# Adjacency aggregation and attention on eight cores: the two halves of a chunk turned and summed one after the other from round 4 on

**Trace summary.** One profiled execution on the slowest core, in us unless ns is written; L12 is line 12 of the kernel. 1 busy time (PEld: TensorE's weight loads), 2 busy tenths in 40 slices (PEclk: granted clock), 3 DMA queues, 4 the chain that ended last, 5 costly groups with the idle time before them and its releaser, 6 DMA issues.

```text
span 157.7 us, 2742 instructions; the slowest of 8 cores (153.7 to 157.7 us)
## 1 busy us (share of the span) xinstructions
PE 117.0 (74%) x905; PEld 101.9 (65%) x905; DVE 119.2 (76%) x303; ACT 65.5 (42%) x187; POOL 58.4 (37%) x68
## 2 busy tenths in 40 slices
PE   0093439996898287859599599999989799995800
PEld 0092339985777266747479387988979699984700
DVE  5157256979999898979875688895978788927692
ACT  3000074999400031364533735754282525646411
POOL 4000000200480188898855075968325041211012
PEclk9998555599999559999959879999999999999965
DMA  3799999799179999999999999999999930000002
GB/s 44 256 318 303 321 363 326 212 314 301 48 226 289 297 313 323 323 334 315 319 309 356 330 328 316 354 338 312 347 319 349 347 148 0 4 0 0 0 0 69
DMA packets 5928, 38.54 MB, mean 244 GB/s; under 512 B 871, under 2 KB 1384, under 8 KB 2024
## 3 DMA queue, kind: packets, MB, share of 16 engines
q0 software_dynamic: 3456, 27.07, 52.2%
q1 hardware_dynamic: 2016, 10.68, 21.6%
q10 hardware_dynamic: 434, 0.53, 1.2%
HBM read 40.04 MB, written 0.26 MB: 256 GB/s over the span
## 4 chain that ended last, share of the span: by engine, by line
DMA 32%; PE 23%; DVE 17%; issue 14%; POOL 6%; ACT 4%; SPq 2%; ACTq 1%; POOLq 0%; DVEq 0%
DMA arena<-rec_rest,index 26%; PE ps L729 8%; DMA arena<-xt 6%; PE ps L624 5%; PE ps L747 3%; DVE weights L932 3%; DVE own L878 3%; PE ps L635 3%; POOL arena L415 2%; PE ps L715 2%; POOL arena L417 2%; DVE a L1018 2%; SPq L354 2%; DVE reach L885 1%; PE ps L702 1%
## 5 line engine op out<-in xcount | busy, mean ns | idle before, releaser
L729 PE MATMUL ps<-xparts,a01t 128*128 128x257 f16 x384 | 51.3, 284 | 2.3 <-ACT a01t L539 2.3
L729 PEld LDWEIGHTS ps<-xparts,a01t 128*128 128x128 fp8e5 x384 | 38.9, 102 | 9.0 <-issue 2.7
L427 POOL TENSOR_TENSOR rstd<-vare,minus_half 128x1 f32<-128x1 f32 x16 | 17.6, 1105 | 37.5 <-DVE vare L1000 37.5
L539 ACT ACTIVATE a01t<-ps 128x512 f32<-128x512 f32 x24 | 13.9, 597 | 32.1 <-PE ps L715 31.9
L624 PE MATMUL ps<-w0t_sb,arena 128*128 128x128 f32 x64 | 14.0, 408 | 12.5 <-DMA arena<-xt 7.6
L715 PE MATMUL ps<-ident,a 128*128 128x128 f32 x96 | 15.2, 291 | 10.1 <-DVE a L1018 6.8
L624 PEld LDWEIGHTS ps<-w0t_sb,arena 128*128 128x128 f32 x64 | 13.2, 314 | 12.9 <-issue 12.9
L715 PEld LDWEIGHTS ps<-ident,a 128*128 128x128 f32 x96 | 11.2, 147 | 12.5 <-DVE a L1018 8.6
L635 PE MATMUL ps<-xparts,own 128*128 128x257 f16 x128 | 15.6, 280 | 1.6 <-DVE own L878 1.6
L635 PEld LDWEIGHTS ps<-xparts,own 128*128 128x128 fp8e5 x128 | 12.5, 100 | 4.0 <-DVE own L878 2.0
L502 ACT ACTIVATE a<-arena 128x512 int8<-128x512 int32 x21 | 13.0, 622 | 2.6 <-issue 2.5
(11 more groups left out here) (135 smaller groups left out, 206.3 us busy)
## 6 DMA issues: line engine op xcount, KB each, us to landing
arena<-own_t SPq DMA_DIRECT2D x8, 1024.0 KB, 13.7
arena<-xt SPq DMA_DIRECT2D x4, 512.0 KB, 8.1
x_own_sb<-x_own ACTq DMA_DIRECT2D x1, 256.0 KB, 9.2
w_all_sb<-w_all ACTq DMA_DIRECT2D x1, 129.0 KB, 9.1
out<-arena SPq DMA_DIRECT2D x1, 128.0 KB, 1.7
out<-arena ACTq DMA_DIRECT2D x1, 128.0 KB, 2.0
arena<-rec_first,index POOLq DMA_INDIRECT x6, 24.0
arena<-rec_rest,index POOLq DMA_INDIRECT x6, 25.7
```

Source lines behind the costliest of these rows:

```text
L427: nc.gpsimd.tensor_tensor(rstd[:, c % OT:c % OT + 1], vare[:, c % OT:c % OT + 1], minus_half[:, 0:1], ALU.pow).then_inc(rstd_ready, 1)
L539: nc.scalar.activation(a01t[:, k % 2, half * N // 8:(half + 1) * N // 8].bitcast(F32), ps[:, 2 + half, :], ACT.Copy).then_inc(copied, 1)
L729: mm = nc.tensor.matmul(ps[:, 4 + k % 2, 0:XW], a01t_tiles[:, k % 2, q, :, b], xparts[:, q * NB + b, :], start=(q == 0 and b == 0), stop=( ...
```

**Starting point.**

| what | value |
|---|---|
| median of 3 runs | 159.98 us |
| the profiled execution, its own time / span of its slowest core (core 6) | 159.49 us / 157.7 us |
| spans of the 8 cores | 153.7 to 157.7 us |
| busy on core 6: TensorE matmuls, VectorE, ScalarE, GpSimd | 117.0, 119.2, 65.5, 58.4 us |
| TensorE on L729 (sums) / L715 (turns) / L747 (attention) | 51.3 / 15.2 / 12.1 us |
| the chain that ended last: DMA / TensorE / VectorE / issue | 32% / 23% / 17% / 14% |

**Reference program.**

```python
def reference(x, adj, W0, b0, W1, a):
    m = (adj == 1).astype(x.dtype)
    agg = (m @ x) / m.sum(axis=1, keepdims=True)
    x = _layernorm(x + agg @ W0.T + b0)

    Wh = x @ W1
    f1, f2 = Wh @ a[:128, 0], Wh @ a[128:, 0]
    e = leaky_relu(f1[:, None] + f2[None, :], 0.2)
    e = where(adj > 0, e, -9e15)
    x = _layernorm(x + elu(softmax(e, axis=1) @ Wh))
    return x
```

**Patch.** From round 4 on, TensorE turns the first half, does the attention of all but the last ready tile, sums the first half, turns the second half, does the attention of the last ready tile, and sums the second half. The chain of the earlier tile moves from behind groups 1 and 3 to behind groups 4 and 6 of the eight groups of matmuls (its transpose and its projection). The four own tiles are attended one round earlier. ScalarE copies the first half ahead of the weights of its round, and the second half behind them. For the very last tile VectorE's product of the first columns waits for its own weights only, and no longer for ScalarE's weights of the other columns.

```diff
+LATE_CHAIN_AT = ((4, 6),)
+HALVES_FROM = 4
-OWN_FRONT = FIRST_SCORES + 2
+OWN_FRONT = FIRST_SCORES + 1
...
-            def front(k):
+            def front(k, half):
-                for half, copied in enumerate((copied_first, copied_last)):
+                for copied in ((copied_first, copied_last)[half],):
...
             def round_of(r, count, n):
                 last = OT + count - 1
+                if r < count:
+                    front(r, 0)
                 for c in there(scores_of(r), count):
                     excess(c, pieces(c, last)[-1])
                 if r < count:
-                    front(r)
+                    front(r, 1)
...
-            def turn(k, between):
-                for half in range(2):
+            def turn(k, halves=(0, 1)):
+                for half in halves:
...
-                    if half == 0:
-                        between()
...
-            def aggregate(k):
-                chains = list(zip(chains_of(k), CHAIN_AT))
-                if k >= 2:
+            def aggregate(k, halves=(0, 1)):
+                chains = list(zip(chains_of(k), CHAIN_AT if len(halves) == 2 else LATE_CHAIN_AT))
+                if k >= 2 and halves[0] == 0:
                     pe.wait_ge(summed, OT + k - 1)
-                for half in range(2):
+                for half in halves:
...
             def attend(c, first, last):
                 pe.wait_ge(prob_ready, c + 1)
+                if c == last:
+                    pe.wait_ge(wh_copied, c + 1)
...
             def round_of(r, count, n):
                 first = 0
-                def attend_own():
-                    for c in own_tiles(r):
-                        attend(c, first, OT + count - 1)
+                last = OT + count - 1
+                if HALVES_FROM <= r < count:
+                    fill = own_tiles(r) + [c for c in there(scores_of(r - 1), count) if c >= OT]
+                    turn(r, (0,))
+                    for c in fill[:-1]:
+                        attend(c, first, last)
+                    aggregate(r, (0,))
+                    turn(r, (1,))
+                    for c in fill[-1:]:
+                        attend(c, first, last)
+                    aggregate(r, (1,))
+                    return
                 if r < count:
-                    turn(r, attend_own)
+                    turn(r)
...
                 nc.vector.tensor_scalar(weight[:, c % 2, cols], e1_rows[:, cols], e2[:, c:c + 1], e2a[:, c:c + 1],
-                                        ALU.mult, ALU.max).then_inc(weight_ready, 1)
+                                        ALU.mult, ALU.max).then_inc(weighed_end, 1)
...
                     first, second = pieces(c, last)
                     weigh(c, first)
-                    dve.wait_ge(weight_ready, c + 2)
+                    dve.wait_ge(weighed_end, 1)
                     nc.vector.tensor_tensor(prob_of(c)[:, first], weight[:, c % 2, first], mask[:, c, first],
                                             ALU.mult).then_inc(prob_ready, 1)
+                    dve.wait_ge(weight_ready, c + 1)
                     masked(c, second, prob_end_ready)
```

More of the change, by code:

```diff
@@ L268, in build @@
         f2a_ready = sem("f2a_ready")
+        weighed_end = sem("weighed_end")
         ends_ready, far_ready, far_turned, top_ready, wide_known = (
```

**Outcome.** New time over old: 1.0122, so slower.

The changed kernel took 162.32 us (median of 13 runs, 160.85 to 164.27) against 160.83 us for the kernel before in the same rounds; the ratio is 1.0122 with a 95% interval of 1.009 to 1.0154. Some executions fall into a slower state, and the ratio is taken from the others alone, so it is not the quotient of the two medians. The changed kernel is slower, by more than the noise: about 2 us by the ratio.

The account below looks back on a forecast made before the run. Gathers set the pace of rounds 7 to 9, so work behind chunk 9's second half counts. Round 11 ends 0.7 us earlier, last sums start 0.6 later, last product gives -0.4: 0.2 slower, 160.2 us, range 158.0 to 161.6.

Parts of the forecast that it names:

- 2.7 us of work: Rounds 4 to 9: one attention tile (0.9 us) and the first half's sums (1.8) no longer stand behind round 9's second half.
- two waits of 0.94 us: Rounds 10 and 11: nothing stands between the first half's turn and its sums, so TensorE waits 0.94 us each, 1.9 together.
- a gain of 0.7 us at the end of round 11: End of round 11: 2.7 us of removed work against 1.9 us of new waits, so it ends about 0.7 us earlier.
- the last tile's sums start later by 1.3 us less the gain: Behind round 11: the projection stands 1.3 us nearer its end, so VectorE's last sums start 1.3 - 0.7 = 0.6 us later.
- The rest hangs on them: Tail: everything behind the last tile's sums follows their start, 0.6 us later than before.
- 0.2 us slower: Whole kernel: the forecast's sum of its terms, giving 160.2 us, no change; within 1% had chance 0.47.
- The last tile's first product no longer waits for ScalarE: -0.4 us: Very end: the last tile's first product (0.44 us) goes off the path, -0.4 us.
- The strongest way to slower: Rounds 10 and 11: new waits lower the clock, sixteen matmuls add about 1.6 us, 161.8; slower by over 1%: 0.23.

**Why the prediction was wrong.**

The forecast was 160.2 us, no change, in a range up to 161.6; measured were 162.32 us and a ratio of 1.0122. The kernel before also came out higher in those rounds (160.83 us) than the 159.98 us that the forecast started from; on that start the ratio gives 161.9 us, still above the range.

**Main cause.** TensorE's clock falls in the tail, because the change leaves TensorE idle longer there. The change moves the chain of the earlier tile towards the end of each round. In the last round that tile's weights come late, VectorE, which works in order, starts the last tile's sums 1.35 us later behind the end of round 11 (2.00 against 0.65 us), TensorE stands idle 2.07 us ahead of the last transpose in place of 1.39 to 1.41, and its clock falls to 1.2 GHz for the last attention, which then takes 4.12 to 5.37 us in place of 3.27. With the idle time filled by matmuls whose result nobody reads, the changed kernel stood at 1.002 of the kernel before, and its stretch from the end of round 11 to the end of the last attention fell from 9.94 to 7.88 us: 2.06 us are the slow clock. The move of the chain by itself, in the kernel before, made it 2.56% slower (1.15 to 3.97%); taken back in the last round alone, with all else of the change in place, it left the changed kernel 0.64% faster than before (0.18 to 1.1%).

Step by step:

- *TensorE will not wait for the second half of chunk 9, and 2.7 us of work no longer stand behind it, but two waits of 0.94 us come in rounds 10 and 11: a gain of 0.7 us at the end of round 11.* The two waits measured 0.94 us each, as forecast. The gain came out near the forecast in part by luck. From chunk 9's second half to the end of round 11, the stretch that the forecast counted, the mean over the cores fell from 18.16 to 17.72 us, 0.4 us; from chunk 10's first half it fell from 14.15 to 13.56, 0.6 us. The forecast was read on a single core, and later arrivals set the end on others: in the kernel before, four of the 8 cores (0, 2, 5, 7) ended round 11 just 11.22 to 11.23 us behind chunk 10's second half; in the changed kernel six of them ended it 13.53 us behind chunk 10's first half. With the new order kept to rounds 4 to 9, TensorE waited 1.38 to 2.13 us for chunk 10's second half, and nothing was gained (1.0043). The end itself, 140.15 us on the mean against 140.13, did not move in the one profile of each kernel: in the profile of the changed kernel chunk 10's first half was ready 0.6 us later (126.59 against 125.98), and one profile of each cannot say whether that belongs to the change.
- *The projection stands three groups nearer to the end, so the last tile's sums start later by 1.3 us less the gain.* Right: 1.35 us later behind the end of round 11 (2.00 against 0.65).
- *"The rest hangs on them", that is, all behind the sums moves with them and takes as long as before.* **This step failed.** It put the clock in the tail at nothing. The delay is idle time of TensorE, and here that had a price of its own: the 24 passes of the last attention took 4.12 to 5.37 us in place of 3.27. With the idle time filled they took 2.88, and the stretch from the end of round 11 to the end of the last attention was 2.06 us shorter, 7.88 us: 0.96 more than the 6.92 of before, which is the later start of 1.35 less 0.39 for the last product. The forecast's 0.2 us slower plus that term is 2.3 us; measured are 1.22% of 160.8 us, 2.0 us (1.4 to 2.5 by the interval).
- *The last tile's first product no longer waits for ScalarE: -0.4 us.* Right as a mechanism: with the clock held, the stretch from the last projection to the end is 3.21 us in place of 3.60 in the three other kernels that were run with the edit. In the changed kernel it does not show, because the attention ahead of it is late anyway.
- *The strongest way to slower: the clock falls behind the new waits of rounds 10 and 11, 161.8 us.* The right mechanism at the wrong place; that its 161.8 us lies near the measured time is luck. The granted clock was 1.00 through both rounds, and with both waits in place but the last round's chain early the kernel was faster than before. The clock fell behind round 11, where 0.41, 2.07 and 0.37 us of idle time have little work between them. The forecast had worked out that the last tile's sums would start 1.3 us later behind round 11, which makes this very gap longer, and did not put the clock's price on it.

The Trainium skill (TensorE: Matmul & The Clock Gate, What's actually happening) says that the slow clock is the default state and that activity releases it. The trace agrees: with matmuls put into the idle time of the tail, and nothing else changed, the clock stayed at 1.00 in place of 0.51.

What stays open: the late chain alone, in the kernel before, measured 2.56% where its profile accounts for 1.7% (2.80 of 160.2 us), inside its interval of 1.15 to 3.97%; and, in the changed kernel with the last round's chain early, how much of its 0.64% is the split of rounds 4 to 11 rather than the earlier sums and the last product. From the profiles, 0.62 us (6.92 - 6.30) lies behind round 11 and 0.3 us (14.15 - 13.85) before it. Why 1.39 to 1.41 us of idle time in the kernel before left the clock up and 2.07 did not is not shown.

**What to carry to other kernels.**

When a change moves work from one place in a round to another, follow the slowest in-order consumer to the end of the kernel: a link that has slack in the middle rounds can have none in the last. Here the kernel was 0.64% faster than before with the chain late in rounds 4 to 10 alone, and 1.22% slower with it late in round 11 too, so the last round wanted its own order. Price idle time of TensorE with the clock, and look for it in the tail, where the matmuls behind a gap are few and all of them lie on the path. When a producer such as a gather sets the pace, getting ahead of one arrival can buy a wait for the next; look at the next two arrivals, on all cores, before counting the gain.

**What the hardware showed unexpectedly.**

The clock's fall had no single length of wait behind it. In the kernel with the new order in rounds 4 to 9 alone, waits of 1.38, 1.54, 1.74 and 1.83 us for chunk 10's second half left eight matmuls of attention at 1.06 us, and waits of 1.77, 1.84, 1.90 and 2.13 us on the other cores of the same execution were followed by 1.51 to 1.93 us for them. With the late chain alone, in the kernel before, all 8 cores had the 2.06 or 2.07 us of idle time, and on one of them the 24 passes still took the 3.27 us of before. In the changed kernel the fall also came at different moments behind the same gap: the last projection took 0.49 us on three cores, 0.61 on one and 0.80 or 0.81 on four, and the 24 passes 4.12 to 5.37 us. Matmuls whose result nobody reads cost nothing where the engine would have waited: 24 of them fitted into the gaps, and the last transpose came 3.98 us behind the end of round 11 with them and 3.97 without.
